# Splitting the last scaling of a row-weighted mean between ScalarE and VectorE

## The edit

VectorE no longer multiplies the first half. ScalarE does, in two instructions of 64 columns for each partition (one for each group of 128 rows, with one scale for each partition), and stores the first half from its own queue. VectorE selects the scale of the second half and multiplies that half as before; SyncE stores it.

```diff
@@ sync
-            sp.wait_ge(divided, 1)
-            sp.dma_start(out[:, own(0), :], result[:, own(0), :]).then_inc(out_stored, 16)
+            sp.wait_ge(last_divided, 1)
+            sp.dma_start(out[:, own(1), :], result[:, own(1), :]).then_inc(out_stored, 16)
             sp.wait_ge(out_stored, 32)
@@ vector
-            def divide(half):
-                dve.wait_ge(scaled, 1 + half)
-                nc.vector.tensor_tensor(result[:, own(half), :], groups[:, half, :, 1:],
-                                        scale[:, own(half)].unsqueeze(2).broadcast_to([P, TILE_GROUPS, DIM]),
-                                        ALU.mult).then_inc(divided, 1)
-
             dve.wait_ge(scale_cleared, 1)
             look_at_sums(0)
             choose_scale(0)
             look_at_sums(1)
-            divide(0)
             choose_scale(1)
-            divide(1)
+            dve.wait_ge(scaled, TILES)
+            nc.vector.tensor_tensor(result[:, own(1), :], groups[:, 1, :, 1:],
+                                    scale[:, own(1)].unsqueeze(2).broadcast_to([P, TILE_GROUPS, DIM]),
+                                    ALU.mult).then_inc(last_divided, 1)
@@ scalar
-            act.wait_ge(divided, 2)
-            act.dma_start(out[:, own(1), :], result[:, own(1), :]).then_inc(out_stored, 16)
+            act.wait_ge(scaled, 1)
+            for h in range(TILE_GROUPS):
+                nc.scalar.activation(result[:, h, :], groups[:, 0, h, 1:], mybir.ActivationFunctionType.Copy,
+                                     scale=scale[:, h:h + 1]).then_inc(first_divided, 1)
+            act.wait_ge(first_divided, TILE_GROUPS)
+            act.dma_start(out[:, own(0), :], result[:, own(0), :]).then_inc(out_stored, 16)
```

More of the change, by code:

```diff
@@ L111, in weighted_mean_kernel @@
         scaled = sem("scaled")
-        divided = sem("divided")
+        first_divided = sem("first_divided")
+        last_divided = sem("last_divided")
         out_stored = sem("out_stored")
```

## The program it belongs to

```python
out = jnp.matmul(inputs, embeddings)
s = jnp.sum(inputs, axis=-1, keepdims=True)
out = jnp.where(s > 0, out / s, jnp.zeros_like(out))
```

## Where the time went without the edit

| | us |
|---|---|
| median of 3 runs (lowest to highest) | 77.41 (77.27 to 77.51) |
| the profiled execution | 77.33 |
| its span in the trace | 75.0 |
| VectorE busy in the span | 44.3 |
| ScalarE busy in the span | 1.9 |
| share of the span's chain on DMA / TensorE / VectorE | 73% / 15% / 1% |

### One profiled run, no edit

How to read it: one execution, slowest core, us unless ns; L and a number is a source line. 1 busy time by engine, 2 the same in 40 slices (tenths; PEclk the granted TensorE clock), 3 DMA queues, 4 the chain that set the end, 5 groups by cost and what they waited for, 6 DMA issues and landing times.

```text
span 75.0 us, 911 instructions
## 1 busy us (share of the span) xinstructions
PE 50.4 (67%) x312; PEld 16.4 (22%) x312; DVE 44.3 (59%) x47; ACT 1.9 (3%) x3; POOL 35.9 (48%) x38
## 2 busy tenths in 40 slices
PE   0076959486683929295775939293957789999930
PEld 0011203030211213030302112130302132228920
DVE  4462709285664929193755739191937588999150
ACT  6000000000000000000000000000000000003000
POOL 6102409376573919294765839192846663300000
PEclk9999999999999999999999999999999999999999
DMA  0999999999999999999999999999999999999402
GB/s 17 391 418 435 442 413 435 450 405 435 442 413 442 435 405 450 405 442 442 405 435 420 420 450 413 428 442 405 442 423 412 426 413 401 399 390 391 134 0 70
DMA packets 3941, 28.95 MB, mean 386 GB/s; under 512 B 444, under 2 KB 868, under 8 KB 2020
## 3 DMA queue, kind: packets, MB, share of 16 engines
q1 hardware_dynamic: 3796, 28.87, 92.3%
q10 hardware_dynamic: 144, 0.07, 0.3%
HBM read 28.80 MB, written 0.13 MB: 386 GB/s over the span
## 4 chain that ended last, share of the span: by engine, by line
DMA 73%; PE 15%; SPq 5%; issue 2%; DVE 1%; DVEq 0%
DMA ring<-packed_dram 45%; DMA shrinking<-packed_dram 28%; PE products L153 10%; PE by_row L161 5%; SPq L129 2%; SPq L137 2%; SPq L127 1%; SPq L133 1%; DVE result L258 0%; DVE scale L253 0%; DVE positive L245 0%; DVE inverse L247 0%; SPq L130 0%; DVEq L252 0%; DVEq L244 0%
## 5 line engine op out<-in xcount | busy, mean ns | idle before, releaser
L153 PE MATMUL products<-ring 128*64 128x512 f32 x144 | 33.5, 601 | 15.7 <-DMA ring<-packed_dram 15.7
L208 DVE TENSOR_TENSOR lane_acc<-ring,lane_acc 128x1024 f32<-128x1024 f32 x24 | 29.5, 1229 | 20.9 <-DMA ring<-packed_dram 20.4
L282 POOL TENSOR_TENSOR pool_acc<-ring,pool_acc 128x512 f32<-128x512 f32 x24 | 30.6, 1277 | 20.5 <-DMA ring<-packed_dram 19.6
L153 PEld LDWEIGHTS products<-ring 128*64 128x64 f32 x144 | 9.3, 136 | 40.5 <-DMA ring<-packed_dram 26.8
L153 PE MATMUL products<-head 128*64 128x512 f32 x12 | 5.4, 1029 | 4.9 <-DMA head<-packed_dram 4.9
L208 DVE TENSOR_TENSOR lane_acc<-shrinking,lane_acc 128x1024 f32<-128x1024 f32 (+1 forms) x7 | 7.5, 1076 | 1.5 <-DMA shrinking<-packed_dram 1.3
L153 PE MATMUL products<-shrinking 128*64 128x512 f32 x28 | 7.5, 603 | 0.7 <-DMA shrinking<-packed_dram 0.7
L208 DVE TENSOR_TENSOR lane_acc<-head,lane_acc 128x1024 f32<-128x1024 f32 (+1 forms) x3 | 3.2, 1051 | 3.0 <-DMA head<-packed_dram 3.0
L282 POOL TENSOR_TENSOR pool_acc<-shrinking,pool_acc 128x512 f32<-128x512 f32 x2 | 2.6, 1282 | 2.4 <-DMA shrinking<-packed_dram 2.4
L282 POOL TENSOR_TENSOR pool_acc<-head,pool_acc 128x512 f32<-128x512 f32 x1 | 1.3, 1273 | 4.8 <-DMA head<-packed_dram 4.8
L153 PEld LDWEIGHTS products<-shrinking 128*64 128x64 f32 x28 | 2.0, 135 | 6.3 <-DMA shrinking<-packed_dram 4.3
(11 more groups left out here) (19 smaller groups left out, 6.3 us busy)
## 6 DMA issues: line engine op xcount, KB each, us to landing
ring<-packed_dram SPq DMA_DIRECT2D x12, 1728.0 KB, 13.5
shrinking<-packed_dram SPq DMA_DIRECT2D x1, 1440.0 KB, 16.5
tail<-packed_dram SPq DMA_DIRECT2D x5, 288.0 KB, 21.3
head<-packed_dram SPq DMA_DIRECT2D x1, 1152.0 KB, 5.6
shrinking<-packed_dram SPq DMA_DIRECT2D x1, 1152.0 KB, 18.9
shrinking<-packed_dram SPq DMA_DIRECT2D x2, 576.0 KB, 20.3
head<-packed_dram SPq DMA_DIRECT2D x1, 576.0 KB, 3.4
shrinking<-packed_dram SPq DMA_DIRECT2D x1, 288.0 KB, 21.1
```

The source lines that it names most:

```text
L153: return nc.tensor.matmul(products[DIM * tile:DIM * (tile + 1), :], chunk[:, 0:DIM], chunk[:, DIM:], start=False, stop=False, skip_group_c ...
L208: nc.vector.tensor_tensor(lane_acc[:, 0:lanes, :], chunks, lane_acc[:, 0:lanes, :], ALU.add).then_inc(vector_added, 1)
L282: nc.gpsimd.tensor_tensor(pool_acc[:, :], chunk, pool_acc[:, :], ALU.add).then_inc(pool_added, 1)
```

## On the chip

Run time stayed within half a per cent, down by 0.33%.

The changed kernel took 77.30 us (median; the kernel before 77.51 us in the same comparison), a ratio of 0.9967 with a 95% interval of 0.9952 to 0.9982: 0.21 us less by the medians, 0.26 us by the ratio. The forecast was 77.43 us, in effect no change. Ratios and the medians of the time outside the span leave out runs more than 1.5% above the fastest of their kernel.

What follows compares the result with a forecast made beforehand. The input stream was taken to fill nearly the whole span, the second half's store to set its end. From 77.41 us, 0.03 gained and 0.05 lost to overlapping stores gave 77.43 us, range 77.22 to 77.65.

Steps and rivals of the forecast that it cites:

- 77.41 - 0.03 + 0.05 = 77.43: Sum for the span's end: 77.41 us before, 0.03 gained at the last store's issue, 0.05 lost to overlapping store transfers.
- VectorE's first multiply runs inside a wait: In VectorE's closing chain: the 0.27 us multiply hides in the second select's wait for its reciprocal; removal gains 0 to 0.08 us.
- ScalarE's price: First half's end: two 64-column multiplies cost at most 0.6 us with a wait; store leaves 72.8 to 72.9, overlap 0 to 0.1.
- The way to slower: ScalarE's two instructions late or serial, its store issued after 73.04 us, meeting the other: 77.76 us; slower by over 0.3%: 0.22.

## Review

### Why the prediction was wrong

- **The main cause of the gain is that VectorE runs one instruction less, not that the work is split.** With one idle memset added to VectorE in the changed kernel the time was 77.44 us against 77.45 before (ratio 0.9999); with one memset merged away in the kernel before, and its scaling left whole on VectorE, it was 77.08 (ratio 0.9954); with the two stores alone changed over it was 77.46. Behind the program's last instruction the trace has an exchange of 18 updates of one semaphore; in the kernel before, the sixth came 1.05 us after the span's end, in both kernels with one VectorE instruction less at 0.64. The reading that fits all records is that VectorE halts once, for some 0.3 to 0.5 us, at a place that moves with its instruction count: before, while the exchange waits for it (0.41 us); after, one step later, where only one group of semaphores begins to be cleared late (1.32 us in place of 0.77), beside the clearing of the others. With four idle memsets more the trace shows VectorE held up ahead of the exchange, right behind its last multiply, by 0.27 us.
- **The step that failed** is the sum "77.41 - 0.03 + 0.05 = 77.43": to the time before it added a gain of 0.03 us at the last store's issue and a cost of 0.05 us for stores that overlap, both inside the span. It put the change of the time outside the span at nothing, without a reason. That time was 2.34 us before and 2.06 us after (medians). These 0.28 us are the whole gain (0.21 us by the medians, 0.26 by the ratio); the span did not shrink. That 77.30 us still lies in the forecast's range of 77.22 to 77.65 is luck: nothing in the sum stood for what moved the time.
- **That VectorE's first multiply runs inside a wait, so that its removal gains next to nothing in the span, was right.** Without VectorE's first multiply the second select still started 0.26 us behind its reciprocal (0.27 before), and the last multiply 0.20 us behind its select, as before. The chain from the first compare to the last store's issue was 1.27 us in both kernels (71.77 to 73.04 before, 71.94 to 73.21 after).
- **ScalarE's price was right.** Its two multiplies of 64 columns took 0.52 us together (0.31 us each, overlapping), where at most 0.6 was allowed with a wait. The first store left 0.18 us ahead of the second, where 0.2 was forecast, and both landed in 1.6 us. Their packets do overlap, by 0.18 us; the last landing took 1.64 us in place of 1.58 by the records, so the overlap cost some 0.06 us, where 0 to 0.1 was allowed.
- **The way to slower, ScalarE being late enough to delay the end, did not come about:** the first half's store left 0.18 us before the second's.
- The Trainium skill, page "Runtime: NRT & Kernel Launch", section "The ~15µs preamble/postamble breakdown", lists a barrier, a clearing of 51 semaphores by each engine and another barrier behind every kernel; the groups seen here (156 to 206 is 51) agree. It gives the three about 1.5, 1.5 and 2 us; here both barriers and the clearing together ended 2.02 to 2.45 us after the span's end, well under that sum.
- The same page of the Trainium skill, section "Instruction fetch mechanics", says that the sequencer fetches its stream in blocks through its own DMA queue, and that crossing a block's boundary is mostly hidden. Here a packet of 8,192 bytes of the kind "instruction" starts 0.47 to 0.65 us behind each late step behind the span. If the halt is such a crossing, which no run shows, it was not hidden: it held up the sixth update by 0.41 us.

What stays open: whether and why the merged memset (77.08 us) gives more than the change (77.30 us); the median spans differ by 0.1 us (75.1 against 75.2) and the times outside by 0.08, and the intervals of the two ratios overlap. What makes VectorE halt is not shown either. That it is the crossing of a block of instructions fits its move with the count and the packet behind it. But the packet starts after the late step, when the halt is over, so VectorE did not wait for the bytes of that packet.

### What to carry to other kernels

For a short kernel compare the time less the span as well as the span: a difference of some tenths of a microsecond can lie behind the last instruction, where no row of the timeline shows it. Before a gain of that size is put down to a rearrangement, run the rearranged kernel with the instruction count of each engine restored by an idle instruction. Such a gain belongs to this program's length: here one idle memset took it away again (77.44 us).

### What the runs showed of the hardware that was not expected

- One instruction more or less on VectorE, placed in idle time at the start, moved the time by some 0.25 us (one memset more in the changed kernel: ratio to the kernel before from 0.9967 to 0.9999) and 0.37 us (one less in the kernel before: 77.45 to 77.08 us). The time outside the span moved by 0.27 and 0.36 us: practically all of it lies behind the span.
- Four more in the kernel before took the late steps out of the tail (the time outside the span fell from 2.34 to 1.90 us) but brought an 8,192-byte instruction packet among two stores of 64 KB, whose landing went from 1.6 to 1.9 and 2.2 us. Nine of the 144 packets of each store ran only after it, the first store's right behind its end.
